# A decoder layer whose self-attention value product stands in front of the maxima products

### What is the reference?

```python
# x [32,112,256], ctx [32,375,256], mask [32,375]
x = x + self_attn(layernorm(x), Wq, Wk, Wv)          # 16 heads of 16, softmax over 112 keys
x = x + cross_attn(layernorm(x), ctx, mask, ...)     # 4 query heads of 64, one K/V head, rmsnorm, rope
x = x + ffn(layernorm(x), ...)                       # 8 experts, top 1, 256 -> 1024 -> 256, gelu

def self_attn(x, Wq, Wk, Wv):
    q, k, v = (x @ W.T for W in (Wq, Wk, Wv))        # split into 16 heads
    attn = softmax(einsum('nhqd,nhkd->nhqk', q, k) / sqrt(16))
    return einsum('nhql,nhld->nhqd', attn, v)

def ffn(x, ...):
    logits = (x @ w_red) @ normalised(wg).T
    idx, score = argmax(softmax(logits)), max(softmax(logits))
    h = gelu(x @ w1[idx] + b1[idx])
    return (h @ w2[idx] + b2[idx]) * score
```

### What does the change do?

On TensorE `v(S)` moves from behind x3's transposes to the place in front of `self_max(S, 0)`, and x2's transposes from between the two groups of maxima products to behind them. Before the first iteration `v(0)` moves in front of the filler products (`spin`), which drop from 36 to 20. On ScalarE `v_copy(S)` moves from behind `q_copy(C)` to the place in front of `squares(S)`. Nothing that is computed changes.

```diff
--- before.py
+++ after.py
@@ -658,11 +658,13 @@
                 if L_on:
                     cross_exp_last(L)
                 if S_on:
+                    v(S)
+                if S_on:
                     self_max(S, 0)
+                if S_on:
+                    self_max(S, 1)
                 if C_on:
                     x2_turn(C)
-                if S_on:
-                    self_max(S, 1)
                 if L_on:
                     cross_pv(L, C_on)
                 if S_on:
@@ -683,8 +685,6 @@
                     q_turn(C)
                 if R_on:
                     x3_turn(R, C_on)
-                if S_on:
-                    v(S)
                 if R_on:
                     router_logits(R)
                 if N_on:
@@ -699,11 +699,11 @@
             spin(24)
             self_max(0, 0)
             self_max(0, 1)
-            spin(36)
+            v(0)
+            spin(20)
             self_scores(0)
             self_shift(0, 0)
             self_shift(0, 1)
-            v(0)
             x_turn(1)
             pe.wait_ge(Z["weights_ready"], 1)
             iteration(0, L_on=False, R_on=False, Q_on=False)
@@ -945,6 +945,8 @@
                 if L_on:
                     cross_exp(L, (2,))
                 if S_on:
+                    v_copy(S)
+                if S_on:
                     squares(S)
                 if C_on:
                     x2_copy(C)
@@ -964,8 +966,6 @@
                     x3_copy(R)
                 if C_on:
                     q_copy(C)
-                if S_on:
-                    v_copy(S)
                 if N_on:
                     x_copy(N)
 
```

### What does the profiler show before the change?

The page is one execution under the profiler, slowest core; times in us unless marked ns, Lnnn a source line. Parts: engine busy times, 40 slices in busy tenths (PEclk is TensorE's granted clock), DMA queues, the critical chain, the costliest instruction groups (busy, mean ns, idle before and its releaser), DMA issues.

```text
span 884.8 us, 26402 instructions
## 1 busy us (share of the span) xinstructions
PE 849.6 (96%) x7885; PEld 728.5 (82%) x7886; DVE 518.1 (59%) x1596; ACT 457.4 (52%) x1318; POOL 348.5 (39%) x495
## 2 busy tenths in 40 slices
PE   7799999999999999999999999988999999999993
PEld 6588888888888888888888888777999999999992
DVE  4567777778777877788778777753222222222221
ACT  2356655665566565656555655532544445555550
POOL 2334434444454345334533443312343444344431
PEclk8899999999999999999999999999999999999997
DMA  6223433343334333322222225242112111111110
GB/s 176 68 76 95 112 94 76 91 112 91 80 88 114 88 90 83 114 61 68 61 62 61 68 66 140 94 153 79 43 51 54 53 54 49 54 51 53 49 49 9
DMA packets 37917, 69.16 MB, mean 78 GB/s; under 512 B 11442, under 2 KB 23201, under 8 KB 37506
## 3 DMA queue, kind: packets, MB, share of 16 engines
q1 hardware_dynamic: 31826, 55.93, 23.9%
q0 software_dynamic: 6064, 12.89, 4.9%
HBM read 57.25 MB, written 12.46 MB: 79 GB/s over the span
## 4 chain that ended last, share of the span: by engine, by line
PE 90%; DVE 2%; issue 2%; DMA 1%; ACT 1%; POOL 0%; ACTq 0%; DVEq 0%; POOLq 0%
PE pair L790 14%; PE bank L800 14%; PE bank L590 9%; PE bank L417 7%; PE bank L461 6%; PE pair L541 5%; PE bank L426 4%; PE pair L523 3%; PE pair L530 3%; PE bank L474 3%; PE bank L603 3%; PE bank L572 3%; PE bank L468 3%; PE pair L545 3%; PE pair L492 2%; PE pair L510 2%
## 5 line engine op out<-in xcount | busy, mean ns | idle before, releaser
L833 ACT ACTIVATE arena<-bank 128x224 f32<-128x224 f32 (+1 forms) x323 | 122.7, 390 | 146.9 <-PE bank L461 46.5
L790 PEld LDWEIGHTS pair<-arena 128*128 128x128 f32 x1120 | 130.4, 192 | 3.1 <-ACT arena L833 1.4
L790 PE MATMUL pair<-arena 128*128 128x128 f32 x1120 | 130.9, 275 | 0.9 <-ACT arena L833 0.9
L800 PE MATMUL bank<-mem,arena 128*128 x560 | 126.9, 380 | 1.6 <-ACT arena L1029 1.5
L800 PEld LDWEIGHTS bank<-mem,arena 128*128 128x128 f32 x560 | 103.7, 190 | 14.8 <-issue 2.2
L1029 ACT ACTIVATE arena<-pair,arena 128x128 f32<-128x128 f32 x280 | 76.0, 382 | 60.0 <-PE bank L800 58.3
L1437 POOL TENSOR_SCALAR arena<-arena 112x1 f32<-112x1 f32 x96 | 19.9, 207 | 191.6 <-DVE arena L1058 189.0
L907 ACT ACTIVATE probx<-pair,arena 125x448 f32<-125x448 f32 x96 | 57.4, 631 | 71.7 <-PE pair L545 71.7
L417 PE MATMUL bank<-ident,arena 112*128 112x112 f32 (+3 forms) x546 | 85.9, 271 | 5.0 <-issue 1.8
L1376 DVE COPY arena<-mem 128x1024 f32 x35 | 24.3, 694 | 112.6 <-PE pair L790 111.7
L590 PE MATMUL bank<-arena,probx 125*112 125x65 f32 x768 | 82.3, 264 | 0.2 <-ACT probx L907 0.2
(11 more groups left out here) (150 smaller groups left out, 1514.4 us busy)
## 6 DMA issues: line engine op xcount, KB each, us to landing
arena<-in_ctx SPq DMA_DIRECT2D x32, 375.0 KB
ctxT<-in_ctxT SPq DMA_DIRECT2D x32, 375.0 KB, 3.0
mem<-in_w SPq DMA_DIRECT2D x20, 512.0 KB, 7.9
mem<-in_w SPq DMA_DIRECT2D x2, 3072.0 KB, 13.5
mem<-in_x SPq DMA_DIRECT2D x32, 112.0 KB, 7.1
x_rows<-arena SPq DMA_DIRECT2D x32, 112.0 KB, 1.9
x_rows<-mem SPq DMA_DIRECT2D x32, 112.0 KB, 2.0
arena<-in_b SPq DMA_DIRECT2D x1, 1024.0 KB, 5.0
```

What stands on the lines that cost most here:

```text
L790: mm = pe.matmul(hT_ps[odd][:, k, :], w1_now[:, c, P * k:P * k + P], xsT[:, c, :], start=(c == 0), stop=(c == KC - 1))
L800: mm = pe.matmul(y_ps, hidT[:, k, :], w2[:, e, FC + k, :], start=(k == 0), stop=(k == FC - 1))
L833: return act.activation(dst, src, ACT.Copy)
```

### How long did it take before?

| what | value |
|---|---|
| median of 3 runs (lowest, highest) | 889.33 us (886.94, 894.19) |
| the profiled execution's own time | 886.52 us |
| its span | 884.8 us |
| its mean granted TensorE clock | 0.987 |
| TensorE matmul busy | 849.6 us, 96% |
| VectorE busy | 518.1 us, 59% |
| ScalarE busy | 457.4 us, 52% |
| GpSimd busy | 348.5 us, 39% |
| TensorE's share of the chain that ended last | 90% |
| TensorE busy from 300 to 560 us | 259.40 of 260.00 us |

### Faster or slower?

Slower: a run takes 0.55% more time than it did.

| what | before | after |
|---|---|---|
| median of 20 runs each | 891.07 us | 894.78 us |
| ratio to before, 95% interval | | 1.0055 (1.0036 to 1.0073) |
| the profiled execution's own time | 886.52 us | 892.29 us |
| its span | 884.8 us | 890.5 us |
| TensorE matmul busy | 849.6 us | 844.1 us |

The kernel became slower by about 0.55% by the ratio, or 4.9 us of 891; the two medians lie 3.7 us apart. The ratio is taken from the fast executions of each kernel; one of the kernel after took 2101.86 us, for a reason that is not known, and does not enter it. The span is 5.7 us longer although TensorE is busy for 5.5 us less: it stands idle for 11.2 us more.

What follows compares the result with a forecast made beforehand. TensorE was taken to bound the 32 pipelined iterations. Net +0.5 us in each of the 29 iterations with logits made +14.5, the start -1.9, sum +12.6: 902 us, range 893.5 to 908.

Steps and rivals of the forecast that it cites:

- The main cause of the slowdown: Router's logits in the loop: without the value product they wait for ScalarE's x3 copy, +0.62 and +0.09, so +0.71 an iteration.
- the gain: x2's transposes between the maxima groups: the second group's wait and refill would lie under the value product, -0.20 an iteration.
- The start: Before the loop: the first value product, 1.91 at the low clock, takes the place of filler products, -1.9 us.
- later maxima do no harm: VectorE's two maxima reductions start later by about the product, but the cross value product still covers them; no cost.
- the query's copy would be done before x's transposes need it: ScalarE's query copy, next after x3's, should be done before x's transposes and the cross maxima need it; no cost.

### Why was the prediction wrong?

The forecast was 902 us, 12.6 more than before. By the ratio the kernel takes 4.9 us more.

**The main cause of the slowdown was named rightly.** The value product had stood between x3's transposes and the router's logits and had hidden ScalarE's copy of x3 there. With it gone TensorE idles 0.45 us for that copy in every iteration, as forecast. From the start of the transposes to the start of the next group it is 0.61 us more, and the logits themselves take 0.09 more: 0.70 together, where 0.71 was forecast. With 0.19 us of transposes put back between, the gap fell to 0.26 and the iteration from 17.83 to 17.62 us. With x's transposes between as well, the gap was nearly gone (0.07), the iteration 17.31 us and the kernel at 0.9856 of the one before (0.9808 to 0.9905).

The loss is larger than the idle time. ScalarE's copies begin at 358.90, just behind the end of the last transpose at 358.86, whereas the value product, which doesn't depend on that transpose, had started 0.17 us before the transposes' end (355.77 against 355.94). The Trainium skill says in "TensorE: Matmul & The Clock Gate", section "Step-by-step: what each phase is for", that the drain of one matmul overlaps the fill of the next, and that an isolated one can't hide it. The traces agree: where TensorE has to wait, the 0.17 us of overlap are lost.

**The step that failed is the gain, put at 0.20 us an iteration.** It measured 0.61. The prediction looked only at the time that x2's transposes hold between the two groups of maxima products, and took its excess for a wait and a refill of the second group that would come to lie under the value product. That time did shrink by 0.19, from 0.44 to 0.25, but only in part for this reason. With the value product and its copy moved and x2's transposes left between the groups, it shrank by 0.10. The other 0.09 is the cost of entering the second group from the transposes, the refill in the prediction's words, and it went because the groups stand together and not because of the value product. And the prediction put at nothing what the maxima groups (0.33) and the cross value product (0.09) give back themselves. In all, 0.5 of the 0.61 came from the two groups standing together:

- 16 maxima products take 0.38 us, 8 of them 0.35, so one group is nearly free (-0.33). The two groups read different halves of the partitions, rows 0 to 63 and 64 to 127. Cut out of the timeline, 0.10 us after the first start 4 of 8 had begun in the kernel before and 6 of 16 after:

```profile
347.63 0.32 PE L492 MATMUL pair<-arena,mem 32*112 32x112 bf16 x4
```

```profile
351.17 0.31 PE L492 MATMUL pair<-arena,mem 32*112 32x112 bf16 x6
```

- Each change from full-height matmuls (112 or 128 rows) to these 32-row ones costs 0.09 us: what stands ahead of a maxima group holds 0.34 instead of 0.25 (transposes), 0.96 instead of 0.87 (value product), 0.34 instead of 0.24 (cross shift). There is one such change less (-0.09).
- The cross value product costs 2.41 behind transposes and 2.50 behind a maxima group (-0.09). This held in all kernels.

The two groups ran at the same time, and the trace shows it. The last matmul of each group raises a semaphore, and its record carries the mark. In 28 of the 32 times that the two groups stand together, the first group's last matmul is the 14th of the 16 to start, 0.21 us after the first start, and the second group's last starts 0.03 us after it. A group that stands alone needs the same 0.21 us to the start of its last. VectorE's first reduction, which waits for the first group alone, confirms it: it starts 0.46 us after that group's start, whether the second group stands right behind (kernel after, 351.17 to 351.63) or not (value product moved alone, 347.39 to 347.85):

```profile
351.63 2.09 DVE L1121 TENSOR_REDUCE arena<-pair 112x8 f32<-112x896 f32 x2 [0.67 <-PE pair L492]
```

```profile
347.85 2.09 DVE L1121 TENSOR_REDUCE arena<-pair 112x8 f32<-112x896 f32 x2 [0.66 <-PE pair L492]
```

The Trainium skill says in "TensorEngine Tiling (Array Packing)", section "Key Properties", that changing the tiling mode drains TensorE, and that different tiles can load and multiply in parallel. The 0.09 us for each entry and the 16 for the price of 8 agree with both. That the adjacency brings the gain is shown by 18.30 us an iteration with x2's transposes between the groups, against 17.83 with them behind.

And the gain needs both parts of the change. With x2's transposes moved alone, the second group waited 0.38 us for ScalarE's third exponential, whose banks it overwrites, and the iteration grew by 0.16 us.

**A loss was left out.** Behind the wait the jump back to the loop's start shows, 0.16 us an iteration: the cross maxima that straddle it took 0.95 instead of 0.79 us. In every kernel with a wait in the last stretch the two halves of the cross maxima start 0.24 us or more apart, in those without one 0.16 (0.19 where the gap was nearly gone), and the same stretch ahead of the loop, in unrolled iterations with the wait, has 0.16. That a waiting TensorE loses the lead with which it otherwise hides the jump is inferred from that pattern.

**The start** was put at -1.9 us, for a first value product of 1.91 us that takes the place of filler products. With the kernel before changed in its start alone, the ratio was 0.9988 (0.9952 to 1.0025): about 1 us, with neither 1.9 nor nothing excluded. The 1.91 us were read from a product at a granted clock of 0.50; in another execution with the same start it ran at 1.00 and took 1.03.

Sum by what was measured: 0.70 - 0.61 = 0.09 us in 29 iterations is 2.6 us, and 0.16 us at 25 jumps of the loop is 4.0. Less about 1 at the start, which isn't settled, that is 5 to 6 us, where the ratio gives 4.9 and the spans of the two profiled executions 5.7. The prediction had 0.71 - 0.20 = 0.5 an iteration.

**That later maxima do no harm was right.** The prediction expected VectorE to take the maxima later, and TensorE not to notice. The reductions waited 21.6 us in all for the products, where they had waited 0.6, and TensorE never waited for them in the loop. That the query's copy would be done before x's transposes need it was right too, but narrowly. With the logits' wait removed, these transposes waited for that copy and started only 0.12 us earlier than in the kernel after, counted from the transposes of the query.

### What carries over to other kernels?

Before an operation is moved in an in-order engine, list what it hid at its old place and look for work to put there; here two pairs of transposes moved into the gap (0.4 us of work) turned a 0.55% loss into a 1.4% gain. When a wait is taken away, look for the next one that ends at the same time: two copies in a row on one engine make two waits, and removing the first moved the gap and saved 0.03 us. Groups of 32-row matmuls cost 0.09 us here at entry and as much at exit, and two groups that read different partitions ran at the same time. So neighbours of one kind gained more than a count of their own times shows.

### What was not expected of the hardware?

- A second group of eight 32-row bf16 matmuls directly behind the first, on the other half of the partitions, added 0.03 us (0.38 against 0.35); with two transposes between, it cost its full 0.35. The last matmul of the first group was then the 14th of the 16 to start, so the starts no longer kept to the order of the program.
- The loop's jump is free where TensorE has not waited late in the iteration (0.16 us between the two halves of the cross maxima). Behind a late wait the two halves started 0.24 to 0.37 us apart, and what followed them came 0.05 us later still.
- The wait of x's turn for ScalarE's copy of the query was, as far as the order of the program shows, noted as "issue": the gap of 0.43 us ended 0.09 us after that copy did and was put down to no engine.
